# Score tiles issued in pairs where an attention step has only one kind, and two loads moved behind the weight pieces

## What was changed

In the steps that have one kind of unit, two units are issued together and the following step has none: M units 0 and 1 in step -5, M units 2 and 3 in step -3; X units 28 and 29 in step 28, X units 30 and 31 in step 30. M unit 4 in step -1 and X unit 27 in step 27 stay alone. The tables STEP_OF, UNITS and AT_UNIT follow from it, and with them `groups_at`: the last X unit now has step 30, so that ScalarE copies the last ctx_raw in step 31 instead of step 32. VectorE's low parts and all fills keep their steps.

The three feed-forward constants, loaded in step 33 behind a wait for the last context product, and the first x for the feed-forward, loaded in step 39, are all loaded in step 41, behind the last weight piece.

```diff
+M_ALONE = {-M_AHEAD: slice(0, 2), 1 - M_AHEAD: slice(0, 0), 2 - M_AHEAD: slice(2, 4), 3 - M_AHEAD: slice(0, 0)}
+X_ALONE = {LAST_STEP - KC + i: slice(LAST_STEP - KC + i, LAST_STEP - KC + i + 2) if i % 2 == 0 else slice(0, 0) for i in range(KC)}
+
+
 def units_at(s):
+    if s in M_ALONE:
+        return M_UNITS[M_ALONE[s]]
+    if s in X_ALONE:
+        return X_UNITS[X_ALONE[s]]
     return M_UNITS[max(s + M_AHEAD, 0):max(s + M_AHEAD + 1, 0)] + (X_UNITS[s:s + 1] if s >= 0 else [])
...
-                if s == FF_FIRST + 1:
+                if s == max(W_SPLIT) - LOAD_AHEAD:
                     sp.wait_ge(ctx_done, KC * PAIRS * B)
-                    for dst, src in ((b2_b, b2), (alpha2_b, alpha2), (gamma2_b, gamma2)):
-                        sp.dma_start(dst[:], src.rearrange("(o n) -> o n", o=1).broadcast_to([P, D])).then_inc(ff_consts_loaded, 16)
-                if s == STEP["G", DC - 1, B - 1] + 2:
+                    sp.dma_start(b2_b[:], b2.rearrange("(o n) -> o n", o=1).broadcast_to([P, D])).then_inc(ff_consts_loaded, 16)
                     sp.wait_ge(gather_done, DC * B)
                     sp.dma_start(x_ff[0][:], rows(x, 0)).then_inc(ff_x_loaded, 16)
+                    for dst, src in ((gamma2_b, gamma2), (alpha2_b, alpha2)):
+                        sp.dma_start(dst[:], src.rearrange("(o n) -> o n", o=1).broadcast_to([P, D])).then_inc(ff_consts_loaded, 16)
```

## What the kernel has to compute

```python
q, k, v = (split_heads(x @ w + b) for w, b in ((wq, bq), (wk, bk), (wv, bv)))
scores = einsum("bhqd,bhkd->bhqk", q, k) * scaling + adj[:, None]
ctx = einsum("bhij,bhjd->bhid", softmax(scores), v)
h = rmsnorm(x + merge(ctx) @ wo + bo, alpha1, gamma1)
y = rmsnorm(h + silu(h @ w1 + b1) @ w2 + b2, alpha2, gamma2)
out = layernorm(x + y)
```

## Baseline

| what | before |
|---|---|
| median of 2 runs | 254.05 us |
| profiled execution: its own time, span of its slowest core | 253.4 us, 251.6 us |
| TensorE products busy | 242.0 us (96%) |
| VectorE busy | 186.8 us (74%) |
| ScalarE busy | 122.6 us (49%) |
| GpSimd busy | 73.9 us (29%) |
| M reads (line 806), mean of one of the 64 | 712 ns |
| X reads (line 816), mean of one of the 64 | 682 ns |

### Profiler output for the unedited kernel

The page is one execution under the profiler, slowest core; times in us unless marked ns, Lnnn a source line. Parts: engine busy times, 40 slices in busy tenths (PEclk is TensorE's granted clock), DMA queues, the critical chain, the costliest instruction groups (busy, mean ns, idle before and its releaser), DMA issues.

```text
span 251.6 us, 3694 instructions; the slowest of 8 cores (250.4 to 251.6 us)
## 1 busy us (share of the span) xinstructions
PE 242.0 (96%) x1293; PEld 180.9 (72%) x1293; DVE 186.8 (74%) x410; ACT 122.6 (49%) x235; POOL 73.9 (29%) x95
## 2 busy tenths in 40 slices
PE   8799999999999999999999999999999999999990
PEld 8567746665556654666545788899999788899990
DVE  4398697788768989979995797687666688517554
ACT  4553497546465755758698546543111134331111
POOL 3000364701010035334724430006943320076000
PEclk9999999999999999999999999999999999999996
DMA  6989520241332185221003454820300000000100
GB/s 130 258 238 284 156 50 4 8 135 22 96 104 61 32 183 111 70 65 64 0 4 82 158 152 141 245 70 3 124 31 31 34 1 31 0 3 23 39 31 31
DMA packets 14274, 20.79 MB, mean 83 GB/s; under 512 B 1454, under 2 KB 10160, under 8 KB 14256
## 3 DMA queue, kind: packets, MB, share of 16 engines
q1 hardware_dynamic: 13628, 18.39, 26.0%
q0 software_dynamic: 624, 2.17, 4.5%
q10 hardware_dynamic: 4, 0.00, 0.0%
HBM read 17.38 MB, written 1.57 MB: 75 GB/s over the span
## 4 chain that ended last, share of the span: by engine, by line
PE 90%; DVE 4%; DMA 2%; ACT 1%; issue 1%; SPq 0%; DVEq 0%
PE fill_ps L955 26%; PE score_ps L955 14%; PE score_ps L1050 14%; PE fill_ps L1118 12%; PE ctx_ps L1064 11%; PE ctx_ps L1118 7%; DMA x_in<-in_xT_dram 2%; PE fill_ps L1021 1%; DVE probs L816 1%; DVE score_ps L806 1%; PE fill_ps L1027 1%; PE fill_ps L1014 1%; PE fill_ps L965 1%; PE score_ps L965 1%; ACT xTh L583 0%
## 5 line engine op out<-in xcount | busy, mean ns | idle before, releaser
L668 ACT ACTIVATE probs<-probs 128x512 f32<-128x512 f32 x64 | 38.7, 630 | 27.9 <-DVE probs L816 27.6
L806 DVE CUSTOM_DVE_ANT_0 score_ps<-score_ps,adj_q 128x512 f32<-128x512 f32 x64 | 42.9, 712 | 10.9 <-PE score_ps L1050 10.7
L816 DVE TENSOR_TENSOR probs<-score_ps,adj_k 128x512 f32<-128x512 f32 x64 | 41.0, 682 | 0.7 <-PE score_ps L1050 0.7
L1064 PE MATMUL ctx_ps<-probs,values 128*64 128x512 f32 x128 | 31.1, 606 | 0.0
L1050 PE MATMUL score_ps<-q_parts,k_parts 49*128 49x512 f32 x192 | 28.9, 406 | 0.5 <-DVE probs L816 0.4
L480 POOL TENSOR_TENSOR values<-values,gamma_b 128x384 f32<-128x384 f32 x8 | 8.2, 1019 | 69.4 <-ACT values L634 69.4
L1050 PEld LDWEIGHTS score_ps<-q_parts,k_parts 49*128 49x128 f32 x192 | 16.8, 185 | 6.8 <-DVE probs L816 4.0
L1118 PE MATMUL fill_ps<-w2h,acth 128*128 128x384 f32 x60 | 20.1, 335 | 0.0
L1118 PE MATMUL fill_ps<-w2h,actl 128*128 128x384 f32 x60 | 20.1, 334 | 0.0
L1118 PE MATMUL fill_ps<-w2l,acth 128*128 128x384 f32 x60 | 20.0, 334 | 0.0
L955 PE MATMUL score_ps<-xTh,w1h 128*128 128x512 f32 x48 | 19.1, 399 | 0.0
(11 more groups left out here) (173 smaller groups left out, 529.4 us busy)
## 6 DMA issues: line engine op xcount, KB each, us to landing
raw_ff<-in_L_gnn_w_dram SPq DMA_DIRECT2D x12, 384.0 KB, 3.6
adj_q<-in_adj_dram SPq DMA_DIRECT2D x8, 256.0 KB, 5.9
adj_k<-in_adjT_dram SPq DMA_DIRECT2D x8, 256.0 KB, 8.1
x_in<-in_xT_dram SPq DMA_DIRECT2D x6, 256.0 KB, 6.8
x_res<-in_x_dram POOLq DMA_DIRECT2D x2, 768.0 KB, 6.9
out_dram<-h_rows SPq DMA_DIRECT2D x8, 192.0 KB, 1.9
ctx_rows<-in_x_dram SPq DMA_DIRECT2D x1, 768.0 KB, 7.3
x_res<-in_x_dram SPq DMA_DIRECT2D x1, 768.0 KB, 4.6
```

Source lines behind the costliest of these rows:

```text
L668: act.activation(probs[:, slot, h, :], probs[:, slot, h, :], ACT.Exp).then_inc(exp_done, 1)
L806: dve.tensor_tensor_reduce(out=score_ps[u % 2][h][:], in0=score_ps[u % 2][h][:], in1=adj_q[:, i, :], scale=-1.0, scalar=BIG, op0=ALU.add, ...
L816: dve.tensor_tensor(probs[:, x_no % PROB_SLOTS, h, :], score_ps[u % 2][h][:], adj_k[:, i, :], ALU.add)\
L1064: last = pe.matmul(ctx_ps[HALF * h:HALF * (h + 1), :], values[:, b, kc, HEADS[pair][h], :], probs[:, x_no % PROB_SLOTS, h, :], start=(kc = ...
```

## Forecast, written ahead of the run

TensorE was taken to bound the kernel, busy 242.0 of 251.6 us. Plus 0.3 us at the start and minus 0.2 us at the attention's end gave 254.1 us against 254.05, range 252.8 to 255.2 us.

## Timing with the edit

Slower: a run takes 1.2% more time than it did.

The kernel got slower: 257.38 us, the median of 11 runs (256.23 to 258.82), against 254.66 us for the kernel before, measured beside it. The ratio is 1.0123, with a 95% interval of 1.0084 to 1.0163. One execution of the kernel before took 273.39 us, and executions that stand out like this, with cores at a lower granted clock, are left out of every ratio and range here. The forecast was 254.1 us, between 252.8 and 255.2.

What follows compares the result with a forecast made beforehand.

Steps and rivals of the forecast that it cites:

- The start: Up to the first wv-low product: VectorE makes wv's low part later, TensorE waits, and the start comes out 0.3 us longer.
- the merge of M units: At the start on TensorE: each merge removes one change between 49-row and 128-row form, 0.3 us each, 0.6 us for two.
- The Silu "stays hidden": Up-projections: the last ctx_raw copy precedes the first Silu and table load; TensorE needs that Silu three blocks later, no cost.
- the two merges of X units: End of the attention on TensorE: merging saves 0.1 to 0.3 us per unit, 0.4 us in all.
- the PSUM bank of the unit ahead: First X pair: its second unit needs a bank VectorE is still reading, so perhaps 0.2 us goes back.
- The slower case that was named: Late wv part and Silu behind the copy both hold TensorE, by 1.3 and some 1.5 us: 256.8 us; slower chance 0.01.
- The moved loads: Constants and x moved back are needed only behind the output projection; counted as nothing.

## Afterwards

### Why the prediction was wrong

**The outcome and its main cause.** The change made the kernel 1.23% slower (0.84% to 1.63%). The main cause is that pairing the X units (the score tiles that are exponentiated) changed the order of work on VectorE and ScalarE at the end of the attention. TensorE then waited 1.3 us on every core before the transposes of h, and the up-projections of batch 0 (h times w1) took up to 1.5 us longer, 1.0 us on the median core. With only the X units paired the time was 2.73% over before, in three executions. With ScalarE's order put back it was 0.58% over. With VectorE's order put back as well it was 0.13% over, which is no measurable difference. Two steps of the prediction failed: the first Silu was said to stay hidden, and the wait before the transposes was not in the sum.

**The start: right in mechanism, somewhat small in size.** The prediction said that the merge of M units (the score tiles read for their row maximum) saves 0.6 us of TensorE's queue, that VectorE now reads the fourth unit before it makes the low part of wv, and that the start comes out 0.3 us longer. On the median core the first product with that low part started at 24.52 us against 24.27, but this holds 0.25 us of luck: the first M unit began that much earlier, ahead of anything that the change touches. Counted from the first M unit the median core lost 0.5 us (10.25 us against 9.75). With VectorE's reads put back between its low parts that product came 0.8 us sooner than before, so the merges had shortened the queue by 0.8 us and the wait, 1.2 to 1.5 us, took more than that.

**The Silu "stays hidden": the first step that failed.** The prediction saw that the last copy of ctx_raw would stand before the first Silu and its table load. It judged that this costs nothing, because TensorE needs that Silu only three blocks later. That bank was indeed free in time. But the Silu is also the head of a chain: it feeds VectorE, whose casts stand ahead of the low part of a weight piece, whose buffer the next load waits for, and ScalarE splits that load before a later Silu. The first Silu was 2.1 us late (6.3 us from the first up-projection instead of 4.2), on every core. On one core of the kernel before, the sixth Silu was done 18.6 us after the first up-projection (152.14 plus 0.67, less 134.20). On the core after that waited longest, TensorE came to want it at 19.7 us (157.53 less the wait of 1.24, less 136.62), so the slack was 1.1 us and not three blocks. After, it was done at 20.8 us, and TensorE waited 1.2 us. That ScalarE's order starts this is shown by the kernel with the copy put back, where the first Silu starts at 4.25 us again and six of eight cores lose nothing; the links in between are read from the rows. A late weight piece adds to it: with the X pairs and the four loads in their old place, one core waited 4.85 us.

**The transposes: a wait that the prediction did not have.** It gave 0.4 us to the two merges of X units and took 0.2 us back for the PSUM bank of the unit ahead. But a second resource has the same kind of limit: VectorE's read needs one of three probs slots, freed by a context product that the pair pushed behind itself. The gamma addition of row 3 of h stood behind that read, and the transposes behind it: plus 1.57 us in this stretch on the median core. VectorE stood 0.85 us before the blocked read with the gamma addition queued behind it. The Trainium skill, "PSUM — Partial Sum Buffer", section "Engine vs sequencer instructions", says that VectorE's and ScalarE's queues are strictly first in, first out, and that matmuls keep program order. The trace agrees.

**The gain of the X merges: mis-sized.** It was put at 0.4 us, less 0.2 us for the bank. With both orders put back it measured nothing, 110.0 us against 109.99 for the stretch. The second pair gained the 0.2 us that was forecast (1.59 us for its two units instead of 1.79). In the first pair the wait for the bank cost more than that: the trace shows 0.19 us of it as a wait, but the second unit started 1.16 us after the first, and the pair took 2.05 us instead of 1.79. For the M merges 0.3 us each was estimated and about 0.4 us measured: two M units and the two blocks of nine full-width products behind them take 4.96 us in a pair (14.44 to 19.40) and 5.40 us one by one (twice 2.70). The Trainium skill, "TensorEngine Tiling (Array Packing)", section "Key Properties", says that a change of tiling mode drains TensorE. The rows fit this, as a pair has one change to the 49-row form where two single units have two, but no run here isolates the drain.

**The slower case that was named.** The prediction named 256.8 us as its strongest way to a slower kernel, by the late wv part and the Silu behind the copy, and left it outside its range, which ended at 255.2 us. The measured 257.38 us is close, partly by luck: both waits came, with 0.5 us at the start and 1.0 us for the Silu on the median core, less than the 2.8 us that it gave them, and 1.57 us came from the transposes, which it did not name.

**The moved loads: counted as nothing, worth a little.** Alone they gave 0.45% (0.02% to 0.88%), just clear of no change. Over the executions the median core went from 251.0 to 250.8 us on average, the slowest from 252.6 to 251.6 us. In the whole change the up-projections grew by 1.5 us at most, where with the X pairs and the loads in their old place they grew by 1.5 to 7.6 us; these two kernels differ in the M pairs too, which alone left that stretch as it was. The loads have a price in single cores: on one core of the profiled execution x took 12.8 us to land and the slowest weight piece 7.4 us, the rows of batch 1 came late, and TensorE waited 1.2 us before a transpose of batch 1. That link is read from one core's trace and was not isolated.

**What is open.** The whole change with only ScalarE's or VectorE's order put back was not run, so the shares within the 1.23% rest on the marks (0.5 us at the start, 1.57 and 1.0 us) and on the kernels with one part each. Why single cores get a weight piece late was not isolated either; it happens with the M pairs alone in their best order too, where one core's up-projections took 29.7 us instead of 27.7.

### What to carry to other kernels

A pair issued on one engine is not a local edit when all engines walk one table of steps: list for each engine what now stands behind what, and which buffer each moved instruction waits for, all of them and not only the one that the edit is about. A wait "hidden for three blocks" must be followed down the chain (Silu, cast, low part, buffer, load, next Silu) to the place with the least slack. Group the units on the engine that gains from it, and leave the other engines' order as it was: with that, the M pairs went from no measurable difference to 0.39% faster (0.05% to 0.73%).

### What the hardware showed beside that

Waits on TensorE of 1.2 to 1.5 us left the granted clock alone; the eight cores of the changed kernel had 0.991 to 0.997. With the X pairs alone each core had one wait among the up-projections. Waits of 1.2, 1.3, 2.3 and 2.7 us left the clock at 1.00, and waits of 3.05, 3.15, 3.99 and 4.85 us were followed by a granted clock of 0.50. With the first three of these the stretch grew by 1.9 us more than the wait, and with the last by 2.75 us, where it grew by 0.3 us more on the cores that kept their clock. The spread between cores is a quantity of its own in this kernel. The median core of the kernel before took 250.5 to 251.8 us, from one execution to the next, while the slowest took 251.1 to 254.6 us. Moving four loads took 1.0 us off the slowest and 0.2 us off the median core.
